# Three more tiles of row buffer, transposes over six tiles, and column products with the basis as weights, in a two-layer spectral filter

## The chip, the cores and the metric

The kernel runs on one core of a Trainium2 chip. Its engines run side by side and meet only at semaphores: TensorE (PE, with its weight loads shown apart as PEld), VectorE (DVE), ScalarE (ACT), GpSimd (POOL) and SyncE (SP), which here issues the DMAs. The metric is device time in microseconds (us) of one execution, as the median of several.

## What is computed

`x` has 8 images of 256 x 256 pixels with 64 channels in f32, 16.8 MB each. Two layers follow one another:

```python
x = x + _L0_conv_ref(_gn(x), L0_conv_w_real, L0_conv_w_imag)   # modes 0..11 x 0..11 of fft2, real part of ifft2
x = x + _L1_conv_ref(_gn(x), L1_conv_kernel_re, L1_conv_kernel_im)   # modes -16..15 x 0..16 of rfft2
```

`_gn` takes off the mean and divides by the deviation of each pair of channels over an image. `_L0_conv_ref` keeps 12 x 12 Fourier modes, multiplies each by a 64 x 64 complex matrix and transforms back; `_L1_conv_ref` does so for 32 x 17 modes with its own matrices. All is linear but for the norms, so the kernel needs the low modes of each image and the sums of squares, and need not form the intermediate image.

## The kernel before

It has three stages. **Forward** (to about 450 us of the profile): each image is read once and gives its 17 x 17 low modes and its channel sums of squares. **Mixing** (to about 620 us): norms from the modes, both layers' channel matrices. **Inverse** (the rest): each image is read again, the filter's output is added, and the sum is written.

The change is in the forward stage. The tensor `ring` holds one whole image in 8 slots, each of two of the 16 tiles (`TILES`); a tile is 8 columns of each half of the width (`WT`, `WF`). SP loads slot s of image b (`load_x`, L272) when the products of that slot of image b-1 are done (`rows_done`, L287) and, at slots 0 and 4 only, when VectorE has taken the statistics of that half of image b-1 (`stats_done`, L289). VectorE's `statistics` (L738) does an image in two halves of 32 instructions (L744), each after its four slots have landed.

TensorE does four things for an image:

- `row_product` (L352), 16 per image: the row basis (34 columns: 17 modes, cosine and sine) as weights, 512 pixel-channels moving, for two row halves and two width halves; the width halves go to partitions 0 to 33 and 64 to 97 of one of the banks 0 to 3. ScalarE copies a bank to `rows_f` (`store_rows`, L592).
- `turn_group` (L368), 16 per image: four transposes each, of 98 x 128 values of `rows_f` for a channel, into bank 4 or 5 by turns. ScalarE copies each group to `rows_t` (`store_turned`, L599).
- `column_mode` (L381), 17 per image: two products, 128 values of `rows_t` as weights and the column basis (34 columns) moving.
- `complex_modes` (L392): four products that join real and imaginary parts; `store_modes` (L617) puts them to `xm`.

An f32 product is two instructions on TensorE's queue in the trace, a transpose is one.

The order is written out by hand. While image b's rows are made, the rest of image b-1 is done between: four groups of transposes behind each of the row products 0 to 3, then two or three column modes behind each of 4 to 10, and the complex modes behind 12 (`forward`, L80 of TensorE's part, shown below). ScalarE's queue goes in its own order: all 16 `store_turned`, then `store_rows` of tiles 0 to 10, `store_columns`, two more rows, `store_modes`, three rows. `rows_f` has room for one image only, so its first tile may not be overwritten before the last transpose of the image before (`turned`, L591). A row product waits for the copy of the tile four before it, since there are four banks.

After image 7 the same steps are done once more with no row products between. The weights of layer 0 (`w0`, 64 x 9216 values of the real and as many of the imaginary part) are loaded into `arena`, over `rows_f` and, for their last eighth, over `rows_t`: L297, seven eighths after the last transpose and the rest after the last column mode. L445 is the first product that reads them.

Of the kernel before, what the change touches and what calls it, by code (L numbers as in the profile page):

```python
# [27 lines left out]
P = 128  # L28
HT = H // P
# [13 lines left out]
WT = 8  # L43
# [14 lines left out]
QGROUPS = -(-HB // QG)  # L58
PIECES = 2
# [21 lines left out]
EARLY, EARLY_W = columns([("rows", HT * HB), ("cols_in", WF * 2 * NR), ("turn", P), ("flip", P),  # L81
# [12 lines left out]
def constants():  # L94
# [12 lines left out]
    put(early, EARLY, "cols_in", basis.reshape(WF, P, NR, 2).transpose(1, 0, 3, 2))  # L107
# [27 lines left out]
def spectral_layers(nc, x, w_re, w_im, k_re, k_im, early_c, late_c, back_c, out):  # L135
    ctx = ExitStack()
    with ctx:
# [62 lines left out]
        tmp, at1 = part(at1, L0 * B)  # L200
        w0v = w0.rearrange("p (o f) -> p o f", f=L0)
# [39 lines left out]
        cols_done, cols_stored = sem("cols_done"), sem("cols_stored")  # L241
        modes_done, modes_stored = sem("modes_done"), sem("modes_stored")
# [25 lines left out]
        def _(sp):  # L268
# [72 lines left out]
        def _(pe):  # L341
            row_basis = const("rows").rearrange("p (ht k) -> p ht k", ht=HT)
            column_basis = const("cols_in").rearrange("p (wf qn) -> p wf qn", wf=WF)
# [13 lines left out]
            def turn_group(b, g, first):  # L357

                if g == 0:
                    pe.wait_ge(rows_stored, b * TILES + TILES)  # L360
                if not first:
                    pe.wait_ge(turn_stored, b * GROUPS + g - 1)
                    if g < 2:
                        pe.wait_ge(modes_stored, b * 2)
                elif g >= 2:
                    pe.wait_ge(turn_stored, g - 1)
                for j in range(CG):
                    last = nc.tensor.transpose(banks[:, 4 + g % 2, j * P:j * P + HALVES], rows_f[:, g * CG + j, :],  # L368
                                               const("ident", HALVES)[:, 0:HALVES])
                last.then_inc(turned, 1)  # L370

            def column_mode(b, m, first):

                if m == 0:
                    pe.wait_ge(turn_stored, b * GROUPS + GROUPS)
                    if not first:
                        pe.wait_ge(cols_stored, b * 2)
                high, at = m // ML, m % ML * 2 * NR
# [4 lines left out]
                if m == MR - 1:  # L383
                    last.then_inc(cols_done, 1)

            def complex_modes(b):

                pe.wait_ge(cols_stored, b * 2 + 2)
                for minus, mats in ((0, ("ident", "turn")), (1, ("flip", "flipturn"))):
                    for q in range(2):  # L390
                        src = cols_fv[:, q, 16:0:-1, :] if minus else cols_fv[:, q, 0:16, :]
                        last = nc.tensor.matmul(banks[:, 4 + minus, 0:MODES // 2], const(mats[q]), src,  # L392
# [8 lines left out]
            def forward(b, first):  # L401
                for t in range(TILES):
                    row_product(b, t)
                    if t < 4:
                        for g in range(4 * t, 4 * t + 4):
                            turn_group(b - 1, g, first)
                    elif t < 11:
# [559 lines left out]
```

## Time and profile before

| | |
|---|---|
| Median of 3 runs (lowest, highest) | 1289.88 us (1283.23, 1294.89) |
| The profiled execution, its time | 1282.44 us |
| Its span, first to last instruction | 1280.6 us |
| Mean granted TensorE clock | 0.873 of full |
| Busy: PE, PEld, DVE, ACT, POOL | 83%, 49%, 58%, 35%, 1% |
| HBM read, written | 275.26 MB, 134.22 MB |

Busy shares are means over three stages with different limits. The page also gives the busy share in 40 slices of 32 us; the forward stage is the first 14. The traces' times are counted from the start of the span. The profiled execution is 7.4 us below the median of the three runs.

### The profile page before, as it was taken

The numbers are of one execution on the slowest core, as the hardware profiler recorded it, in microseconds if no ns is written. First come the engines' busy times: TensorE is split into PE (matmuls) and PEld (weight loads), VectorE is DVE, ScalarE is ACT, GpSimd is POOL, SyncE is SP. The second block draws the span as 40 slices with busy tenths as digits, with TensorE's granted clock in tenths as the row PEclk, the third lists the DMA queues.
The fourth block names the chain that finished last, engine by engine and source line by source line (L and its number), as shares of the span: only waits on it lengthen the run. The fifth ranks groups of instructions, "written<-read, shape, count | busy, mean of one in ns | idle before, by whom it ended". The sixth has DMA issues, their size and how long they took to land.

```text
span 1280.6 us, 24273 instructions
## 1 busy us (share of the span) xinstructions
PE 1060.8 (83%) x9298; PEld 623.9 (49%) x9298; DVE 736.6 (58%) x1288; ACT 441.9 (35%) x568; POOL 9.5 (1%) x6
## 2 busy tenths in 40 slices
PE   5799989999999887999899898878777778777870
PEld 1243444434434776999745554434444444343430
DVE  1989889888684014444267776545455465544460
ACT  2346455454564311444424241323212223122200
POOL 0000000000000002000000000000000000000000
PEclk9999999999999587999679997787978789778875
DMA  9999999999860512555059999999999999999998
GB/s 352 372 371 391 382 362 374 374 337 350 307 258 0 116 33 79 152 164 164 2 202 386 397 414 410 417 420 420 396 411 415 406 416 389 413 399 402 416 402 337
DMA packets 136931, 410.01 MB, mean 320 GB/s; under 512 B 7232, under 2 KB 42176, under 8 KB 136768
## 3 DMA queue, kind: packets, MB, share of 16 engines
q1 hardware_dynamic: 136896, 409.50, 83.8%
q8 instruction: 27, 0.44, 0.1%
q14 instruction: 8, 0.07, 0.0%
HBM read 275.26 MB, written 134.22 MB: 320 GB/s over the span
## 4 chain that ended last, share of the span: by engine, by line
PE 50%; SPq 20%; DMA 18%; ACT 3%; DVE 3%; issue 2%; DVEq 0%; ACTq 0%
PE banks L352 17%; DMA out<-ring 13%; SPq L319 10%; SPq L275 10%; PE banks L550 6%; PE banks L381 6%; PE banks L491 5%; DMA ring<-in_x 4%; PE banks L368 4%; PE banks L536 3%; PE banks L474 3%; PE banks L445 2%; ACT arena L599 2%; PE banks L392 1%; DVE ring L929 1%
## 5 line engine op out<-in xcount | busy, mean ns | idle before, releaser
L929 DVE TENSOR_TENSOR ring<-ring,banks 128x512 f32<-128x512 f32 x512 | 322.8, 683 | 274.1 <-DMA ring<-in_x 167.3
L550 PE MATMUL banks<-z,back 64*128 64x512 f32 x1024 | 356.7, 753 | 115.8 <-DVE ring L929 97.0
L744 DVE BATCH_NORM_STATS2 arena<-ring 128x6 f32<-128x512 f32 x512 | 305.8, 680 | 79.5 <-DMA ring<-in_x 79.5
L352 PE MATMUL banks<-ring,early 128*34 128x512 f32 x1024 | 251.2, 625 | 34.6 <-DMA ring<-in_x 22.2
L702 ACT COPY z<-banks 128x512 f32<-128x512 f32 x128 | 131.7, 1029 | 393.9 <-PE banks L536 393.9
L550 PEld LDWEIGHTS banks<-z,back 64*128 64x128 f32 x1024 | 137.7, 218 | 195.7 <-DVE ring L929 144.2
L536 PEld LDWEIGHTS banks<-back,qs 64*34 64x34 f32 x4096 | 132.5, 118 | 110.0 <-issue 108.2
L592 ACT COPY arena<-banks 98x512 f32<-98x512 f32 x128 | 131.3, 1062 | 153.2 <-PE banks L352 153.2
L536 PE MATMUL banks<-back,qs 64*34 64x64 f32 x4096 | 152.6, 231 | 1.6 <-ACT qs L694 1.6
L352 PEld LDWEIGHTS banks<-ring,early 128*34 128x34 f32 x1024 | 54.7, 115 | 159.0 <-issue 122.3
L381 PEld LDWEIGHTS banks<-early,arena 128*128 128x128 f32 x544 | 71.6, 209 | 45.6 <-issue 44.6
L599 ACT COPY arena<-banks 128x272 f32<-128x272 f32 x128 | 70.9, 634 | 53.3 <-PE banks L368 52.8
L381 PE MATMUL banks<-early,arena 128*128 128x34 f32 x544 | 77.2, 296 | 0.7 <-ACT arena L599 0.7
L368 PE MATMUL banks<-late,arena 98*128 98x98 f32 x512 | 65.2, 270 | 12.4 <-ACT arena L599 11.1
L368 PEld LDWEIGHTS banks<-late,arena 98*128 98x128 f32 x512 | 49.4, 148 | 47.0 <-issue 23.4
L491 PE MATMUL banks<-arena 128*64 128x64 f32 (+3 forms) x1088 | 69.5, 222 | 0.0
L491 PEld LDWEIGHTS banks<-arena 128*64 128x64 f32 x1088 | 66.3, 138 | 4.1 <-issue 0.2
L694 ACT COPY qs<-banks 34x512 f32<-34x512 f32 (+1 forms) x40 | 37.9, 988 | 38.9 <-PE banks L520 38.9
L860 DVE TENSOR_TENSOR arena<-xm,small 128x128 f32<-128x128 f32 x34 | 9.9, 292 | 52.6 <-PE banks L491 52.6
L474 PE MATMUL banks<-late,arena 128*128 128x128 f32 x272 | 38.9, 288 | 1.0 <-ACT arena L659 1.0
L665 ACT COPY arena<-banks 128x512 f32<-128x512 f32 x34 | 21.3, 626 | 48.6 <-PE banks L474 47.4
L520 PEld LDWEIGHTS banks<-late,early 64*34 64x34 f32 x272 | 23.2, 115 | 29.4 <-issue 29.2
(88 smaller groups left out, 369.6 us busy)
## 6 DMA issues: line engine op xcount, KB each, us to landing
ring<-in_x SPq DMA_DIRECT2D x240, 1024.0 KB, 13.4
out<-ring SPq DMA_DIRECT2D x128, 1024.0 KB, 17.2
arena<-in_L_conv_kernel_re SPq DMA_DIRECT2D x34, 256.0 KB, 2.7
arena<-in_L_conv_kernel_im SPq DMA_DIRECT2D x34, 256.0 KB, 3.1
arena<-in_L_conv_w_real SPq DMA_DIRECT2D x1, 2016.0 KB, 12.8
arena<-in_L_conv_w_imag SPq DMA_DIRECT2D x1, 2016.0 KB, 22.0
early<-in_early_c SPq DMA_DIRECT2D x1, 676.0 KB, 12.9
arena<-in_L_conv_w_real SPq DMA_DIRECT2D x1, 288.0 KB, 8.4
```

Source lines behind the costliest of these rows:

```text
L275: sp.dma_start(xs[:, s, ht].rearrange("p wf w c -> p wf (w c)"), src).then_inc(x_loaded[s], 16)
L319: sp.dma_start(dst, xs[:, s, ht].rearrange("p wf w c -> p wf (w c)")).then_inc(stored[s], 16)
L352: last = nc.tensor.matmul(banks[half * HALF:half * HALF + HB, t % 4], row_basis[:, ht], xs[:, t // 2, ht, half, (t % 2) * WT:(t % 2 + 1) * ...
L368: last = nc.tensor.transpose(banks[:, 4 + g % 2, j * P:j * P + HALVES], rows_f[:, g * CG + j, :], const("ident", HALVES)[:, 0:HALVES])
L381: last = nc.tensor.matmul(banks[:, 6 + high, at:at + 2 * NR], rows_t[:, i * 2 * C:(i + 1) * 2 * C], column_basis[:, half], start=(half == ...
L491: last = nc.tensor.matmul(banks[0:C, 6 + i, a * 2 * B:(f + 1) * 2 * B], ktv[:, i, f], xstv[:, i, a:f + 1], start=True, stop=True)
L536: last = nc.tensor.matmul(banks[half * HALF:half * HALF + HB, ZBANKS[n % 4], c * PW:(c + 1) * PW], qsv[0:KROWS, zg * ZG + c, :], inverse_b ...
L550: nc.tensor.matmul(banks[:, 4 + t % 4, :], inverse_basis("rows", half, ht * P, P), zv[half * HALF:half * HALF + KROWS, j % 2, w_at:w_at + ...
L592: nc.scalar.copy(rows_f[:, :, t * WT:(t + 1) * WT].rearrange("k c w -> k w c"), banks[0:HALVES, t % 4, :].rearrange("k (w c) -> k w c", c= ...
L702: nc.scalar.copy(zg_view[:, j % 2, zg * ZG:(zg + 1) * ZG, :], banks[:, ZBANKS[n % 4], :].rearrange("p (o w) -> p o w", o=ZG)).then_inc(z_s ...
L744: last = nc.vector.bn_stats(bnv[:, hf, g, :], xpos[:, hf, g])
L929: v.tensor_tensor(dst, dst, banks[:, 4 + t % 4, :].rearrange("p (w c) -> p w c", c=C), ALU.add).then_inc(added, 1)
```

## The change

1. **More room for rows.** `rows_f` gets three more tiles (`EXTRA`), 152 columns for 128. Images with an even number lie at tiles 0 to 15 of it, odd ones at tiles 3 to 18 with their first three tiles at 16 to 18, so that tiles 0 to 2 of an image never overwrite what is still to be transposed. For odd images the transposed columns are rotated, and a second, rotated column basis makes up for it. The loop over images now has two images in its body.
2. **Transposes spread and on four banks.** Their groups stand behind row products 0 to 5 as 3, 3, 3, 3, 2, 2 and go to banks 4 to 7 by turns. ScalarE copies tiles 0 to 2 in between, and tiles 3 to 5 after the last group.
3. **Column products the other way round.** The column basis (34 columns) is the weights, and `rows_t` moves: a piece of one mode (128 wide, 2 products) and two pieces of eight modes (512 wide, two column tiles, 4 products each), behind row products 7, 8 and 9. ScalarE copies each to the new `cols_t`. 17 transposes of 34 x 128 turn them back (behind row product 11), and `store_back` does what `store_columns` did. The complex modes go behind product 13, on banks 6 and 7.
4. **`w0` in one go** after the last transpose. VectorE clears banks 4 to 7 as well at the start.

```diff
+EXTRA = 3
+TURN_TILES = [3, 3, 3, 3, 2, 2]
+TURN_BANKS = 4
+PIECE_TILES = (1, 2, 2)
+PIECE_WIDTH = (2 * C, BANK, BANK)
+PIECE_START = (2 * BANK, 0, BANK)
+PIECE_BANKS = (5, 6, 7)
+PIECES_AT, BACK_TURN_AT, MODES_AT = (7, 8, 9), 11, 13
...
-        rows_f, at = part(0, C * WH, HALVES)
+        rows_f, at = part(0, C * (WH + EXTRA * WT), HALVES)
...
+        cols_t, at = part(at, ML * 2 * C, HALVES)
...
-            over_rows = C * WH // L0
-            for a, e, used, count in ((0, over_rows, turned, B * GROUPS), (over_rows, C, cols_done, B)):
-                sp.wait_ge(used, count)
-                for rows, w in ((slice(0, C), w_re), (slice(C, P), w_im)):
-                    sp.dma_start(w0v[rows, a:e], w.rearrange("c o m n -> c o (m n)")[:, a:e]).then_inc(w0_loaded, 16)
+            sp.wait_ge(turned, B * GROUPS)
+            for rows, w in ((slice(0, C), w_re), (slice(C, P), w_im)):
+                sp.dma_start(w0v[rows], w.rearrange("c o m n -> c o (m n)")).then_inc(w0_loaded, 16)
...
-                if not first:
-                    pe.wait_ge(turn_stored, b * GROUPS + g - 1)
-                    if g < 2:
-                        pe.wait_ge(modes_stored, b * 2)
-                elif g >= 2:
-                    pe.wait_ge(turn_stored, g - 1)
+                if g >= TURN_BANKS:
+                    pe.wait_ge(turn_stored, b * GROUPS + g - TURN_BANKS + 1)
...
-                for half in range(WF):
-                    i = half * MR + m
-                    last = nc.tensor.matmul(banks[:, 6 + high, at:at + 2 * NR], rows_t[:, i * 2 * C:(i + 1) * 2 * C],
-                                            column_basis[:, half], start=(half == 0), stop=(half == WF - 1))
...
+                for half in range(WF):
+                    for tile in range(PIECE_TILES[i]):
+                        a = half * HB * C + tile * ML * 2 * C + PIECE_START[i]
+                        last = nc.tensor.matmul(banks[tile * HALF:tile * HALF + HB, PIECE_BANKS[i], 0:w],
+                                                column_basis[:, odd, half], rows_t[:, a:a + w],
+                                                start=(half == 0), stop=(half == WF - 1))
...
+                        last = nc.tensor.transpose(to, cols_t[k, at:at + 2 * C], late[k, k])
...
-                if reused and t == 0:
+                if reused and t == EXTRA:
                     act.wait_ge(turned, b * GROUPS)
...
             nc.vector.memset(banks[:, 0:4, :], 0.0).then_inc(banks_cleared, 1)
+            nc.vector.memset(banks[:, 4:8, :], 0.0).then_inc(banks_cleared, 1)
```

How the instructions move, at three places. First TensorE's queue in the forward stage, before, from the last group of transposes behind row product 3 to the column modes behind product 6 (L352 row products, L368 transposes, L381 column modes):

```order
L368 MATMUL banks<-late,arena 128x98 [waits turn_stored]
L368 MATMUL banks<-late,arena 128x98 x3
L352 MATMUL banks<-ring,early 34x512 [waits rows_stored,x_loaded2]
L352 MATMUL banks<-ring,early 34x512 x3
L381 MATMUL banks<-early,arena 128x34 [waits turn_stored]
L381 MATMUL banks<-early,arena 128x34 x3
L352 MATMUL banks<-ring,early 34x512 [waits rows_stored,x_loaded2]
L352 MATMUL banks<-ring,early 34x512 x3
L381 MATMUL banks<-early,arena 128x34 x6
```

And in the change, from the last product of the first piece to row product 11, with the pieces (L398) and the 17 transposes back (L415) (L369 is the row product):

```order
L398 MATMUL banks<-arena,early 34x128
L369 MATMUL banks<-ring,early 34x512 [waits rows_stored,x_loaded4]
L369 MATMUL banks<-ring,early 34x512 x3
L398 MATMUL banks<-arena,early 34x512 x4
L369 MATMUL banks<-ring,early 34x512 [waits rows_stored,x_loaded4]
L369 MATMUL banks<-ring,early 34x512 x3
L398 MATMUL banks<-arena,early 34x512 x4
L369 MATMUL banks<-ring,early 34x512 [waits rows_stored,x_loaded5]
L369 MATMUL banks<-ring,early 34x512 x3
L369 MATMUL banks<-ring,early 34x512 [waits rows_stored,x_loaded5,cols_stored]
L369 MATMUL banks<-ring,early 34x512 x3
L415 MATMUL banks<-late,arena 128x34 x17
```

The 34 column products of seven places have become ten products at three places and 17 transposes at one.

Second, ScalarE's queue at the start of image 1, before (L592 copies rows, L599 copies transposes):

```order
L599 COPY arena<-banks 128x4x68 [waits turned] x16
L592 COPY arena<-banks 98x8x64 [waits turned,rows_done]
L592 COPY arena<-banks 98x8x64 [waits rows_done] x10
L608 COPY arena<-banks 128x9x2x17 [waits cols_done]
L608 COPY arena<-banks 128x8x2x17
```

and in the change, at the same image (L640 copies rows, L647 copies transposes, L656 the first piece):

```order
L647 COPY arena<-banks 128x4x68 [waits turned] x3
L640 COPY arena<-banks 98x8x64 [waits rows_done]
L647 COPY arena<-banks 128x4x68 [waits turned] x3
L640 COPY arena<-banks 98x8x64 [waits rows_done]
L647 COPY arena<-banks 128x4x68 [waits turned] x10
L640 COPY arena<-banks 98x8x64 [waits turned,rows_done]
L640 COPY arena<-banks 98x8x64 [waits rows_done] x4
L656 COPY arena<-banks 34x128 [waits cols_done]
```

The copy of rows that waits for the last transpose was the image's first and is now its fourth, behind the copies of all groups.

Third, SP's queue after the last image, from the loop's end to the first matrices of layer 1 (L303), before:

```order
L284 COMPARE_AND_BRANCH
L297 DMA arena<-in_L_conv_w_real 64x8064 [waits turned]
L297 DMA arena<-in_L_conv_w_imag 64x8064
L297 DMA arena<-in_L_conv_w_real 64x1152 [waits cols_done]
L297 DMA arena<-in_L_conv_w_imag 64x1152
L303 DMA arena<-in_L_conv_kernel_re 128x4x128 [waits y0_done]
```

and in the change (L314 loads `w0`, L320 the matrices):

```order
L303 COMPARE_AND_BRANCH
L314 DMA arena<-in_L_conv_w_real 64x9216 [waits turned]
L314 DMA arena<-in_L_conv_w_imag 64x9216
L320 DMA arena<-in_L_conv_kernel_re 128x4x128 [waits y0_done]
L320 DMA arena<-in_L_conv_kernel_im 128x4x128
```

The last eighth of `w0` no longer waits for the column products, and goes with the rest.

## Rows read from the trace of the kernel before

**Rows 1.** The page: busy in 40 slices of 32 us, tenths.

```profile
PE   5799989999999887999899898878777778777870
DMA  9999999999860512555059999999999999999998
```

**Rows 2.** Chain that ended last, 0 to 480 us: start, duration, engine, line.

```profile
57.08 1.91 PE banks L352 x8
...
101.58 2.07 PE banks L392 x8
...
111.83 1.02 PE banks L368 x8
...
367.83 1.03 PE banks L368 x8
...
371.89 1.03 PE banks L368 x8
...
386.87 1.84 PE banks L352 x8
388.71 1.46 PE banks L381 x12
...
410.95 5.30 PE banks L352 x24
```

**Rows 3.** Timeline, 306 to 341 us: start, duration, engine, line [idle before].

```profile
316.45 1.02 PE L368 MATMUL banks<-late,arena 98*128 98x98 f32 x8 [0.37 <-ACT arena L599]
...
329.21 1.08 ACT L599 COPY arena<-banks 128x272 f32<-128x272 f32 x2 [0.18 <-PE banks L368]
330.10 3.91 ACT L592 COPY arena<-banks 98x512 f32<-98x512 f32 x4
331.20 3.36 PE L352 MATMUL banks<-ring,early 128*34 128x512 f32 x8 [1.56 <-ACT arena L592]
```

**Rows 4.** Stretch of 1 us: PE, PEld, DVE, ACT, POOL busy, PEclk, DMA share, GB/s.

```profile
331.00:332.00 1.00, 0.80 (x2) 0.20 (x4) 1.00 (x3) 1.00 (x3) 0.00 (x0) 0.50 1.01 381
```

**Rows 5.** Timeline of VectorE: statistics of second halves, images 0, 5 and 6.

```profile
50.62 19.08 DVE L744 BATCH_NORM_STATS2 arena<-ring 128x6 f32<-128x512 f32 x32 [2.63 <-DMA ring<-in_x]
...
275.07 19.26 DVE L744 BATCH_NORM_STATS2 arena<-ring 128x6 f32<-128x512 f32 x32 [3.62 <-DMA ring<-in_x]
...
326.50 19.22 DVE L744 BATCH_NORM_STATS2 arena<-ring 128x6 f32<-128x512 f32 x32 [6.23 <-DMA ring<-in_x]
```

**Rows 6.** Page, groups: busy, mean ns of one | idle before.

```profile
L520 PEld LDWEIGHTS banks<-late,early 64*34 64x34 f32 x272 | 23.2, 115 | 29.4 <-issue 29.2
L665 ACT COPY arena<-banks 128x512 f32<-128x512 f32 x34 | 21.3, 626 | 48.6 <-PE banks L474 47.4
```

**Rows 7.** Timeline, 368 to 470 us: after the last row product.

```profile
417.34 0.89 PE L368 MATMUL banks<-late,arena 98*128 98x98 f32 x8 [1.11 <-ACT arena L592]
...
422.43 1.29 ACT L599 COPY arena<-banks 128x272 f32<-128x272 f32 x2 [0.34 <-PE banks L368]
...
429.62 0.54 SPq L297 DMA_DIRECT2D arena<-in_L_conv_w_real  x1
...
430.29 14.72 PE L381 MATMUL banks<-early,arena 128*128 128x34 f32 x68 [0.70 <-ACT arena L599]
...
445.82 1.27 PE L392 MATMUL banks<-arena,late 128*128 128x272 f32 x2 [0.80 <-ACT arena L608]
...
458.86 11.40 PE L445 MATMUL banks<-arena 128*64 128x64 f32 x101
```

**Rows 8.** Stretch in the last column modes, columns as in rows 4.

```profile
438.00:445.00 7.00, 7.00 (x33) 6.87 (x33) 0.00 (x0) 0.00 (x0) 0.00 (x0) 0.50 1.06 221
```

**Rows 9.** Timeline of TensorE, 10 to 56 us: row products that wait for landings.

```profile
39.08 3.63 PE L352 MATMUL banks<-ring,early 128*34 128x512 f32 x16 [1.49 <-DMA ring<-in_x]
...
50.54 5.33 PE L352 MATMUL banks<-ring,early 128*34 128x512 f32 x16 [2.71 <-DMA ring<-in_x]
```

**Rows 10.** Page, DMA issues: KB each, us to landing.

```profile
arena<-in_L_conv_w_imag SPq DMA_DIRECT2D x1, 2016.0 KB, 22.0
```

More of the change, by code:

```diff
@@ L58 @@
 QGROUPS = -(-HB // QG)
+EXTRA = 3
+TURN_TILES = [3, 3, 3, 3, 2, 2]
+TURNS_OF = [range(sum(TURN_TILES[:t]), sum(TURN_TILES[:t + 1])) for t in range(TILES)]
+TURN_BANKS = 4
+PIECE_MODES = BANK // (2 * C)
+COLUMN_PIECES = 3
+PIECE_TILES = (1, 2, 2)
[3 more added lines that the diff above has]
+PIECES_AT, BACK_TURN_AT, MODES_AT = (7, 8, 9), 11, 13
 PIECES = 2
@@ L78, in columns @@
     return out, at
[L81 removed]
+EARLY, EARLY_W = columns([("rows", HT * HB), ("cols_in", 2 * WF * 2 * NR), ("turn", P), ("flip", P),
                           ("flipturn", P), ("minus_j", P), ("place_re", P), ("place_im", P), ("place_conj", P),
@@ L367, in turn_group, with column_piece @@
                 for j in range(CG):
-                    last = nc.tensor.transpose(banks[:, 4 + g % 2, j * P:j * P + HALVES], rows_f[:, g * CG + j, :],
+                    last = nc.tensor.transpose(banks[:, 4 + g % TURN_BANKS, j * P:j * P + HALVES],
+                                               rows_f[:, g * CG + j, odd * EXTRA * WT:odd * EXTRA * WT + WH],
                                                const("ident", HALVES)[:, 0:HALVES])
                 last.then_inc(turned, 1)
-            def column_mode(b, m, first):
-                if m == 0:
+            def column_piece(b, odd, i):
+                if i == 0:
@@ new lines, in column_piece, with may_turn_back, turn_back, pairs @@
+                last.then_inc(cols_done, 1)
+            def may_turn_back(b, pieces):
+                pe.wait_ge(cols_stored, b * COLUMN_PIECES + pieces)
+            def turn_back(b, waits):
+                def pairs(m0, m1):
+                    for m in range(m0, m1):
+                        tile = m // ML
+                        at = (m - tile * ML) * 2 * C
+                        k = slice(tile * HALF, tile * HALF + HB)
+                        to = banks[:, 5, 2 * C + (m - ML) * 2 * NR:2 * C + (m - ML + 1) * 2 * NR] if tile else \
+                            banks[:, 4, m * 2 * NR:(m + 1) * 2 * NR]
+                        last = nc.tensor.transpose(to, cols_t[k, at:at + 2 * C], late[k, k])
+                    return last
+                if waits:
+                    may_turn_back(b, 2)
+                pairs(ML - 1, ML)
+                pairs(0, PIECE_MODES)
+                pairs(ML, ML + PIECE_MODES)
+                if waits:
+                    may_turn_back(b, COLUMN_PIECES)
+                pairs(PIECE_MODES, ML - 1).then_inc(back_turned, 1)
+                pairs(ML + PIECE_MODES, MR).then_inc(back_turned, 1)
@@ L399, in _, with forward @@
                 row_product(0, t)
-            def forward(b, first):
+            def forward(b, odd, first):
                 for t in range(TILES):
+                    if t == BACK_TURN_AT:
+                        may_turn_back(b - 1, COLUMN_PIECES)
                     row_product(b, t)
[L404 to L407, printed above, removed]
-                        for m in range((t - 4) * 5 // 2, min((t - 3) * 5 // 2, MR)):
-                            column_mode(b - 1, m, first)
-                    elif t == 12:
+                    for g in TURNS_OF[t]:
+                        turn_group(b - 1, 1 - odd, g, first)
+                    if t in PIECES_AT:
+                        column_piece(b - 1, 1 - odd, PIECES_AT.index(t))
+                    if t == BACK_TURN_AT:
+                        turn_back(b - 1, False)
+                    if t == MODES_AT:
@@ L411, in forward @@
                         complex_modes(b - 1)
             pe.wait_ge(consts_loaded, 32)
-            forward(1, True)
-            with pe.Fori(2, B) as b:
-                forward(b, False)
+            pe.wait_ge(banks_cleared, 2)
+            forward(1, 1, True)
+            with pe.Fori(1, B // 2) as bb:
+                for odd in range(2):
+                    forward(2 * bb + odd, odd, False)
             for g in range(GROUPS):
-                turn_group(B - 1, g, False)
-            for m in range(MR):
-                column_mode(B - 1, m, False)
+                turn_group(B - 1, 1, g, False)
@@ L421, in _ @@
+            for i in range(COLUMN_PIECES):
+                column_piece(B - 1, 1, i)
+            turn_back(B - 1, True)
             complex_modes(B - 1)
             pe.wait_ge(sumsq_done, B)
-            pe.wait_ge(cols_stored, 2 * B)
+            pe.wait_ge(back_stored, 2 * B)
             for b in range(B):
-                last = nc.tensor.matmul(banks[0:G, 6, b:b + 1], sumsqv[:, b, :], const("ones"), start=True, stop=True)
+                last = nc.tensor.matmul(banks[0:G, 4, b:b + 1], sumsqv[:, b, :], const("ones"), start=True, stop=True)
```

104 lines of the change are left out of this document (61 added, 43 removed).

## The prediction

> **What bounds the kernel now.** I began with the page's busy slices [rows 1]: TensorE is at 8 or 9 tenths from the second slice to the 13th, while the DMA engines fall to nothing in the 13th. So the forward stage ends on TensorE, alone, some 40 us after the last landing of x. All of the change that can matter lies before 460 us; later stages are left as they are, and I cost them at nothing. They start with other data and other waits, and nothing in them knows when the stage ended.
>
> Next the chain of waits [rows 2]. The reader is to see one pattern seven times over: the first transposes behind row product 0 are at 111.83 and at 367.83 us, five images apart, so an image takes (367.83 - 111.83)/5 = 51.2 us. The chain of these images is TensorE's own line almost throughout. Its parts are: a row product in a series takes 5.30/3 = 1.77 us, 1.84 with another kind of work behind it; the step from one turned tile to the next is 371.89 - 367.83 = 4.06 us; 12 instructions of column modes take 1.46, 0.122 each; the complex modes 2.07.
>
> The timeline shows the holes [rows 3]. Between the first and the second pair of groups TensorE waits 0.37 us for ScalarE, since there are two banks. After the fourth tile it waits 1.56 us: ScalarE copies rows 0 to 3 only behind the 16th group. And the row product after that hole takes 3.36 us for 1.91, because the granted clock is 0.50 there, the 1.2 GHz level, while TensorE had stood still for the microsecond before [rows 4].
>
> The parts add up: 16 row products 28.3, 12 changes of work at 0.07 (1.84 - 1.77) 0.8, 16 groups at (4.06 - 1.84 - 0.37)/4 = 0.46 give 7.4, 68 column instructions 8.3, modes 2.1, four short waits 1.5, the long one 1.6, the slow clock 1.4: 51.4 against 51.2 measured.
>
> Last, VectorE's timeline, for the next bound [rows 5]. The statistics of second halves begin at 50.62 (image 0) and 275.07 (image 5): 44.9 us an image, each time after a wait for a landing. From 275.07 to 326.50 it is 51.4: by then the loads wait for TensorE's row products. So loads and statistics alone go at 44.9 us.
>
> **The change, part by part.** *Spread transposes, four banks, three more tiles.* The 0.37 us waits go: a group now waits for the copy of four groups before. The 1.56 us wait goes too: rows 0 to 2 are copied between the groups. What is late next is tile 3, copied after group 15, which row product 7 waits for. ScalarE does four row copies in 3.91 us [rows 3], 0.97 each, and a group copy in about 0.6. In the turned tiles it has at most 1.0 + 3 x 0.6 = 2.8 us of work per 3.3 us of TensorE's. The last group's copy ends 0.7 us after its transposes and tile 3's at 1.7, under row product 6 (1.77). I cost that wait at 0.1 us, at nothing in the sum; uncovered it is a rival. With no hole the slow clock goes as well. Worth 1.5 + 1.6 + 1.4 = 4.5 us an image.
>
> *Column products.* Out: 68 instructions, 8.3 us. In: each of the two wide pieces is a row product in form (34 columns of weights, 512 moving, two column tiles), 1.77 us; the piece of one mode is four instructions of 128 columns, at the complex modes' 2.07/8/272 = 0.95 ns a column 0.12 each, 0.5. If two tiles at once did not hold for this data, a 512-wide instruction would be 0.49 and a piece 3.9, so the pieces are 4.0 to 8.3; they have the row product's form, so 4.0. The 17 transposes back have no row of their size. Their weights are 128 columns as in the column modes, 0.122 each, which I take: 2.1. Bounds: 0.115 for the 34-column load of the 64-channel transposes [rows 6], and 14.72/68 = 0.217 for column modes at the slow clock [rows 7]: 2.0 to 3.7. Changes of work: 11 for 12. Worth 8.3 - 6.1 + 0.1 = 2.3. ScalarE gets three more copies (about 0.6 each [rows 6], 128 x 512 in 0.63); it idles through the column tiles, and the copies have a row product between them and their reader. VectorE's clearing of banks 4 to 7 lies in its first wait for x: nothing. If that cover were gone it would cost 1.8 once. Branches and the larger loop body: nothing, as TensorE's queue runs ahead.
>
> So TensorE needs 51.4 - 4.5 - 2.3 = 44.6, summed anew 44.7. From 57.08, image 1's first product, seven images end at 57.08 + 7 x 44.7 = 370.0. **The data bound** stands next to it: 50.62 + 7 x 44.9 = 364.9 for image 7's last landing, and two row products, 368.4. The two run in step, with tiles 0 to 3 heavier than a slot's landing and 14 and 15 lighter, and each can hold up the other; for this I add 1.5 us. Rows end at 371.5, before 410.95 + 5.30 = 416.25: **-44.7 us**.
>
> The trace shows 16.8 MB in 44.9 us, 374 GB/s. The Trainium skill, "DMA: Bandwidth & Descriptors", section "Where 436 GB/s comes from", puts the limit of HBM traffic for one core at about 358 GB/s, by which an image takes 46.9 us and the rows end at 382, 11 us later than my sum. The trace of this kernel is already above that rate over five images, so the measured rate stands.
>
> *After image 7.* The 16 groups ran alone from 417.34 to 429.62, 12.3 us, at 1.29 us for two copies plus 0.34 wait [rows 7]. With four banks the waits go; groups cost 0.46 at full clock, 0.64 at half: 7.4 to 10.3. I take 10, as the clock was at half here: **-2.3**. The column part then took 430.29 to 445.82. Now it is 4.0 us of pieces at full clock, 7.8 at half (3.36 for a slow row product), the last piece's copy 0.6, which nine transposes cover, eight more, and the store: some 7 to 12 us for 15.5. This hits a new bound. `w0` is issued with the last transpose, at 429.62 before. The seven eighths landed 22.0 us after the second issue [rows 10], 22.6 after the last transpose; the last eighth, 0.59 MB at 221 GB/s [rows 8], adds 2.7: 25.3. L445 began at 458.86, 29.2 after. TensorE's own chain now needs 29.2 - 4 = 25 at half clock and some 20 at full, so the landing decides or ties: **-3.7**, and the rest of the column gain in this tail is lost.
>
> **The sum.** 44.7 + 2.3 + 3.7 = 50.7. The profiled execution's 1282.4 becomes 1231.7. It was 7.4 us below the median of its runs, and nothing here touches that offset, so the forecast of the median is 1289.9 - 50.7 = **1239 us**. A measurement tells about 1% from no change, 13 us.
>
> **Rivals.** *1. The clock still falls.* For: the one fall in each image comes in the transposes' stretch [rows 3, 4], and transposes now run over six tiles and behind product 11; TensorE, in step with the loads, will also wait for landings, and a wait of 2.71 us is followed by two products in 5.33 for 3.63 us. Against: waits of 1.49 us bring no fall [rows 9]; transposes take 1.4 of 3.3 us of a tile where they took 1.85 of 4.06. Price: 1.5 us a fall, one in each image 44.7 + 1.5, rows end at 380.5, 9 us later: 1248. The Trainium skill, "TensorE: Matmul & The Clock Gate", section "Part 4: PE-mode transpose", says that the full clock does not engage for transposes; by it, this rival is what happens. The stretch of four turned tiles at full clock speaks against it, the tail after image 7 for it.
>
> *2. The wait moves* from row product 4 to 7. ScalarE is late by 1.6 us or more because of ten group copies without a row copy between them and then three row copies; with the slow clock behind it 3.0 us an image. Rows end at 57.08 + 7 x 47.7 = 391: 1259.
>
> *3. Pieces or transposes back cost their upper bounds*, for changes between tile shapes or no overlap: 44.7 + 4.3 + 1.6 = 50.6, rows end at 411, with the tail's 6 us: about 1279. Against: the one change of shape that the trace shows, from row products to transposes, costs 0.07.
>
> *4. Slower.* In step with the loads, TensorE waits at every slot, each wait long enough for the clock to fall. The point is (51.2 - 44.7)/1.5 = 4.3 falls an image; at eight, one a slot, an image takes 56.7, rows end at 454, with the tail 1290 + 38 - 6 = 1322. Against: slots land every 5.6 us, and the row products alone between them leave 1.49 us waits, which cost nothing [rows 9]; now other work fills them.
>
> *5. It does not do what it says*: the loads stay 51 us apart, released by something other than TensorE, and nothing is gained. Against: they went at 44.9 before TensorE's lag reached them [rows 5]. Below the forecast there is little: the sum without the friction and with a full clock after image 7 is 1235.
>
> **Chances.** Forecast 0.62, rival 1 0.18, rival 2 0.10, rival 3 0.05, rival 4 0.02, no gain at all 0.03. The range takes in the forecast, its offset of 7.4 either way at the lower end, and rivals 1 and 2: 1227 to 1259. Faster by over 1% (under 1277) 0.94: the forecast, rivals 1 and 2, and 0.04 of rival 3, which mostly stays below its upper bounds. Within 1% 0.04: the rest of it and no gain. Slower 0.02.
>
> **What would show it.** Second-half statistics still 44.9 us apart up to image 7, the last near 365; the first transposes of images 44.7 to 45.5 apart; pieces in 1.8 us; 17 transposes in 2.1; no wait over 0.3 us at row product 7, and PEclk full through the images; TensorE waiting for `in_x` rather than for ScalarE; L445 waiting for `w0`'s landing. I would be wrong by the transposes' clock, by a late ScalarE, or by loads that slow down once TensorE no longer lags behind them.

## The result and the profile after

| | before | change |
|---|---|---|
| Median of 4 runs (lowest, highest) | 1287.14 us (1283.23, 1294.89) | 1227.09 us (1221.34, 1228.87) |
| The profiled execution, its span | 1282.44, 1280.6 us | 1221.34, 1219.5 us |
| Mean granted TensorE clock | 0.873 | 0.881 |

The ratio is 0.9519, 95% interval 0.9459 to 0.9578. In a second measurement (below) it is 0.9582, 0.9564 to 0.9601, or -54 us on 1283.8. The forecast was 0.9605 (1239 on 1289.88): right in direction and place, too small by 3 to 11 us. 1227 is the very edge of the range, and 0.9519 of this measurement's own 1287.14 (1225) lies below it. Of the 12 us between 1239 and 1227.09, 2.7 are the kernel before: a fourth run took its median from 1289.88 to 1287.14.

The page of the change, the slices of 30 us each that answer to [rows 1]:

```profile
PE   5699999999996869997898987788788767877760
PEclk9999999999999879997799987878778788888785
DMA  9999999999986035550499999999999999999998
```

The last load of x and the last row product now lie close together, at the end of slice 12 and the start of slice 13; the DMA's 6 in slice 13 is `w0`. The chain of waits for images 3 to 5 (start, duration, what):

```profile
163.06 15.23 DVE arena L807 x26
178.29 0.21 issue
178.50 3.65 DVE arena L807 x6
182.35 0.54 SPq L294
183.07 8.88 DMA ring<-in_x
...
192.08 1.91 PE banks L369 x8
...
224.97 1.87 PE banks L369 x8
...
233.09 19.03 DMA ring<-in_x
252.25 15.27 DVE arena L807 x26
```

Where before TensorE's line stood alone [rows 2], the chain now goes in most images from statistics (L807) to SyncE's issue (L294), to the landing of x, to the next statistics. In image 4 it goes through TensorE's products instead, which end at 226.84; the statistics of that image's first half end at 226.75, so the two are level. In the second trace of the change (below) images 2 to 6 hang on statistics and loads throughout. Image 7 is TensorE's in both. VectorE's timeline, second halves of images 0, 1 and 7, as in [rows 5]:

```profile
49.10 19.07 DVE L807 BATCH_NORM_STATS2 arena<-ring 128x6 f32<-128x512 f32 x32 [1.37 <-DMA ring<-in_x]
93.51 19.08 DVE L807 BATCH_NORM_STATS2 arena<-ring 128x6 f32<-128x512 f32 x32 [1.23 <-DMA ring<-in_x]
...
361.85 19.16 DVE L807 BATCH_NORM_STATS2 arena<-ring 128x6 f32<-128x512 f32 x32 [1.87 <-DMA ring<-in_x]
```

That is (361.85 - 49.10)/7 = 44.7 us an image. TensorE's timeline in image 4 (start, duration, line, idle before), then stretches of the loop (columns as in rows 4):

```profile
192.08 1.91 PE L369 MATMUL banks<-ring,early 128*34 128x512 f32 x8 [1.80 <-DMA ring<-in_x]
193.92 1.23 PE L385 MATMUL banks<-late,arena 98*128 98x98 f32 x12
195.08 1.91 PE L369 MATMUL banks<-ring,early 128*34 128x512 f32 x8
...
211.62 1.91 PE L369 MATMUL banks<-ring,early 128*34 128x512 f32 x8 [0.28 <-ACT arena L640]
...
218.76 2.07 PE L398 MATMUL banks<-arena,early 128*34 128x512 f32 x8
220.48 3.78 PE L369 MATMUL banks<-ring,early 128*34 128x512 f32 x16
224.20 0.77 PE L415 MATMUL banks<-late,arena 34*128 34x34 f32 x17
224.90 3.63 PE L369 MATMUL banks<-ring,early 128*34 128x512 f32 x16
...
230.52 1.91 PE L369 MATMUL banks<-ring,early 128*34 128x512 f32 x8
```

```profile
190.00:235.00 45.00, 42.06 (x239) 18.07 (x237) 39.44 (x69) 33.78 (x41) 0.00 (x0) 1.00 0.96 376
367.00:376.00 9.00, 7.22 (x64) 5.77 (x64) 9.00 (x16) 8.35 (x16) 0.00 (x0) 1.00 0.00 0
```

The two holes of [rows 3] are gone, 0.28 us is left at row product 7, and the clock is full through this image. It is not in all. It fell to half in image 1, behind a wait for x of 4.39 us, and for some three microseconds each in images 3 and 6:

```profile
146.59 2.91 PE L369 MATMUL banks<-ring,early 128*34 128x512 f32 x8 [2.41 <-DMA ring<-in_x]
280.40 3.58 PE L369 MATMUL banks<-ring,early 128*34 128x512 f32 x8 [2.35 <-DMA ring<-in_x]
```

```profile
281.00:283.00 2.00, 2.00 (x8) 0.41 (x4) 2.00 (x5) 0.00 (x0) 0.00 (x0) 0.50 1.01 391
```

In image 4, from product 0 to product 14 TensorE takes 230.52 - 192.08 = 38.4 us, with two more products 42.0, and then waits for x. After image 7, the rows that answer to [rows 7]:

```profile
368.32 7.29 PE L385 MATMUL banks<-late,arena 98*128 98x98 f32 x64 [1.53 <-ACT arena L640]
375.63 0.54 SPq L314 DMA_DIRECT2D arena<-in_L_conv_w_real  x1
382.92 0.30 PEld L434 LDWEIGHTS banks<-arena,late 128*128 128x128 f32 x2 [0.96 <-ACT arena L664]
401.89 32.05 PE L492 MATMUL banks<-arena 128*64 128x64 f32 x288 [8.17 <-DMA arena<-in_L_conv_w_imag]
```

In order, the span's 61.1 us came from: rows end at 366.8 for 416.2, 49.4; the step from there to the last transpose 8.8 for 13.4, 4.6; from there to the first reader of `w0` (L492, L445 before) 26.3 for 29.3, 3.0; everything behind it 817.6 for 821.7, 4.1.

### The profile page after: what moved, and what is told of

Its sections match the earlier page's. It is cut to its first block, busy times and chain, and to the rows that moved or that the text cites. A ratio compares the mean times of both kernels' runs of the same rounds, so it can differ in the third digit from the quotient of the medians.

```text
span 1219.5 us, 23710 instructions
## 1 busy us (share of the span) xinstructions
PE 1002.4 (82%) x9050; PEld 583.3 (48%) x9050; DVE 737.4 (60%) x1289; ACT 491.3 (40%) x592; POOL 9.5 (1%) x6
## 4 chain that ended last, share of the span: by engine, by line
DMA 35%; PE 27%; SPq 18%; DVE 13%; issue 2%; ACT 2%; DVEq 0%; ACTq 0%
DMA ring<-in_x 21%; DMA out<-ring 12%; SPq L294 11%; DVE arena L807 9%; SPq L336 7%; PE banks L538 6%; PE banks L597 5%; PE banks L369 4%; PE banks L583 3%; PE banks L521 3%; PE banks L492 3%; DMA arena<-in_L_conv_w_imag 2%; DVE ring L993 2%; PE banks L385 1%; PE banks L527 1%
## 5 line engine op out<-in xcount | busy, mean ns | idle before, releaser
L807 DVE BATCH_NORM_STATS2 arena<-ring 128x6 f32<-128x512 f32 x512 | 305.3, 678 | 62.2 <-DMA ring<-in_x 62.2
L369 PE MATMUL banks<-ring,early 128*34 128x512 f32 x1024 | 250.2, 613 | 36.2 <-DMA ring<-in_x 34.2
L597 PEld LDWEIGHTS banks<-z,back 64*128 64x128 f32 x1024 | 140.5, 220 | 195.2 <-DVE ring L993 142.3
L640 ACT COPY arena<-banks 98x512 f32<-98x512 f32 x128 | 179.4, 1465 | 80.9 <-PE banks L369 80.4
L369 PEld LDWEIGHTS banks<-ring,early 128*34 128x34 f32 x1024 | 66.2, 113 | 162.8 <-issue 99.6
L647 ACT COPY arena<-banks 128x272 f32<-128x272 f32 x128 | 70.1, 683 | 25.9 <-PE banks L385 25.9
L538 PE MATMUL banks<-arena 128*64 128x64 f32 (+3 forms) x1088 | 69.5, 222 | 0.0
L538 PEld LDWEIGHTS banks<-arena 128*64 128x64 f32 x1088 | 66.3, 138 | 4.1 <-issue 0.2
L385 PEld LDWEIGHTS banks<-late,arena 98*128 98x128 f32 x512 | 46.1, 144 | 41.4 <-issue 20.0
L385 PE MATMUL banks<-late,arena 98*128 98x98 f32 x512 | 55.5, 257 | 1.6 <-ACT arena L640 1.5
L757 ACT COPY qs<-banks 34x512 f32<-34x512 f32 (+1 forms) x40 | 38.4, 989 | 38.5 <-PE banks L567 38.3
L492 PE MATMUL banks<-arena 128*64 128x64 f32 (+3 forms) x288 | 32.1, 280 | 8.2 <-DMA arena<-in_L_conv_w_imag 8.2
L398 PE MATMUL banks<-arena,early 128*34 128x512 f32 (+1 forms) x160 | 37.2, 528 | 1.3 <-ACT arena L647 1.3
L492 PEld LDWEIGHTS banks<-arena 128*64 128x64 f32 x288 | 32.0, 204 | 8.9 <-DMA arena<-in_L_conv_w_imag 8.9
## 6 DMA issues: line engine op xcount, KB each, us to landing
arena<-in_L_conv_w_real SPq DMA_DIRECT2D x1, 2304.0 KB, 14.7
arena<-in_L_conv_w_imag SPq DMA_DIRECT2D x1, 2304.0 KB, 25.6
early<-in_early_c SPq DMA_DIRECT2D x1, 710.0 KB, 12.5
```

Source lines behind the costliest of these rows:

```text
L369: last = nc.tensor.matmul(banks[half * HALF:half * HALF + HB, t % 4], row_basis[:, ht], xs[:, t // 2, ht, half, (t % 2) * WT:(t % 2 + 1) * ...
L385: last = nc.tensor.transpose(banks[:, 4 + g % TURN_BANKS, j * P:j * P + HALVES], rows_f[:, g * CG + j, odd * EXTRA * WT:odd * EXTRA * WT + ...
L492: last = nc.tensor.matmul(banks[0:C, 3 + t, (a - f0) * 2 * B:(f + 1 - f0) * 2 * B], w0v[:, :, f], xs0f[:, a:f + 1], start=True, stop=True)
L538: last = nc.tensor.matmul(banks[0:C, 6 + i, a * 2 * B:(f + 1) * 2 * B], ktv[:, i, f], xstv[:, i, a:f + 1], start=True, stop=True)
L597: nc.tensor.matmul(banks[:, 4 + t % 4, :], inverse_basis("rows", half, ht * P, P), zv[half * HALF:half * HALF + KROWS, j % 2, w_at:w_at + ...
L640: nc.scalar.copy(rows_f[:, :, at * WT:(at + 1) * WT].rearrange("k c w -> k w c"), banks[0:HALVES, t % 4, :].rearrange("k (w c) -> k w c", ...
```

## The experiments

Each is the changed kernel with one edit. "Against the change" is the difference of ratios from 0.9582, on 1283.6 us. In the trace I compare with the second trace of the change: rows end at 368.7, L492 at 403.9.

**The change once more.** 

> The changed kernel itself once more. In six traces so far the time from the first product of layer 0 (the first that reads w0) to the end of the span is 817.6 to 824.4 us, whatever was changed ahead of it; the kernel before had 821.7 and the change 817.6. Theory A (the 4.1 us that the change's profiled execution gained behind that point are scatter of the later stages): ratio 0.952 to 0.957, and in this trace that time lies anywhere in 817 to 825. Theory B (the later stages gain from the change, for instance by another place of the constants in SBUF): again 817 to 818, and a ratio at or below 0.952.

Ratio 0.9582 (0.9564 to 0.9601), just above what Theory A named, and 822.3 us from L492's start to the end. Over all twelve traces of this case that time is 817.6 to 825.4, the lowest being the change's first. So the 4.1 us are scatter of the later stages, as Theory A has it. Between the two traces of the change it makes 4.7 of 6.7 us. The two ratios are 8 us apart, and about half of that comes from the runs of the kernel before (one of them took 1294.89).

**Two banks for the transposes.**

```diff
-TURN_BANKS = 4
+TURN_BANKS = 2
```

> The changed kernel with its transposes on banks 4 and 5 only, as before; all else as changed. In the trace of the change TensorE's work for an image, from row product 0 of one to that of the next with no wait for x, is 42.0 us, and the halves of x land 44.7 us apart. Theory A (the loads now bound the loop and TensorE has 2.7 us to spare; after image 7 the four banks keep TensorE without gaps and so at the full clock): with two banks a third group waits behind ScalarE's row copy (1.43 us) and a group copy (0.65), about 1.4 us in each of four tiles, so TensorE needs 47.5 us or more, the rows end near 57 + 7 x 47.5 = 390, and the 16 groups after image 7 go back from 7.3 to about 12.3 us with the granted clock at 0.5: about +28 us on the change. Theory B (the banks matter little, the room for rows is what freed the loop; the full clock after image 7 has another cause, the dense work before it): rows end below 375, the 16 groups at full clock: +0 to +10.

Ratio 0.9740 (0.9703 to 0.9776): +20 us, expected +28. Its timeline, one turned tile in the loop and the next:

```profile
206.70 0.90 PE L385 MATMUL banks<-late,arena 98*128 98x98 f32 x8
208.76 0.56 PE L385 MATMUL banks<-late,arena 98*128 98x98 f32 x4 [1.17 <-ACT arena L647]
209.25 1.91 PE L369 MATMUL banks<-ring,early 128*34 128x512 f32 x8
```

The third group waits 1.17 us in three of the four tiles and 0.37 in the fourth, where Theory A had 1.4 in each, and the time from one image's transposes (202.31) to the next's (248.93) is 46.6 us for its 47.5. Rows end at 387.6. The 16 groups after image 7 took 12.5 us, and the clock fell in them:

```profile
394.00:400.00 6.00, 5.87 (x32) 4.42 (x30) 0.00 (x0) 4.46 (x9) 0.00 (x0) 0.50 0.00 0
```

**Column products alone.** No room, no spread, two banks; the buffer keeps its length.

```diff
-EXTRA = 3
-TURN_TILES = [3, 3, 3, 3, 2, 2]
+EXTRA = 0
+ROOM = 3
+TURN_TILES = [4, 4, 4, 4]
...
-TURN_BANKS = 4
+TURN_BANKS = 2
...
-        rows_f, at = part(0, C * (WH + EXTRA * WT), HALVES)
+        rows_f, at = part(0, C * (WH + ROOM * WT), HALVES)
...
```

> The kernel before with the column products turned round and w0 in one go, but transposes as before: four groups behind each of row products 0 to 3, two banks, all row copies of the first four tiles behind the last group (the buffer keeps its 152-column rows). By the measured parts (68 column instructions 8.4 us out; pieces 0.32 + 3.43 and transposes back 0.70 in) an image takes 51.2 - 3.9 = 47.3 us, rows end at 388, the groups after image 7 take 12.3 us and the half clock is back there: about +27 us on the change, some -33 on the kernel before. If the column products were the greater part of the gain: within 10 us of the change. If they were worth only the 2.3 us an image that the prediction gave them: 49 us an image, rows end at 400.

Ratio 0.9791 (0.9770 to 0.9812): +27 us, as expected. From one image's transposes (201.75) to the next's (249.24) it is 47.5 us. So the new column products are worth 51.2 - 47.5 = 3.7 us an image in TensorE's time, where the prediction had 2.3, and seven images with them give most of the -27 us on the kernel before. The gain is net of a small loss: the longer buffer makes ScalarE's row copies slower (the last experiment), and TensorE's wait for them is 1.98 us for 1.56. One part missed: the groups after image 7 took 9.9 us, with the clock at 1.00 from 394 to 400 us.

**Spread transposes alone**, column products in the old form behind row products 6 to 12.

```diff
...
-                    if t in PIECES_AT:
-                        column_piece(b - 1, 1 - odd, PIECES_AT.index(t))
-                    if t == BACK_TURN_AT:
-                        turn_back(b - 1, False)
+                    if 6 <= t < 13:
+                        for m in range((t - 6) * 5 // 2, min((t - 5) * 5 // 2, MR)):
+                            column_mode(b - 1, 1 - odd, m)
...
```

The parts left out bring `column_mode` back, change ScalarE's copies and banks to match, and put the complex modes behind row product 14.

> The change with its column products in the old form: 34 products, two or three modes behind each of row products 6 to 12, modes behind 14; room for three more tiles, four banks and the spread transposes kept, w0 in one go. By the measured parts TensorE needs 42.0 + 8.4 - 4.5 = 45.9 us, just above the loads' 44.7: rows end near 57 + 7 x 46 = 379, and the column products after image 7 take 8.3 us at full clock, hidden by w0's landing: about +12 us on the change. If the loads bound both: +0 to +3. If the clock falls in the long stretch of weight loads with 34 columns: two or three us an image more, +25.

Ratio 0.9677 (0.9654 to 0.9701): +12 us, as expected. Image to image it is 248.51 - 202.52 = 46.0 us, with no wait of TensorE for ScalarE or (after the first) for x, and rows end at 381.8. After image 7 the old column products ran at half clock (0.50 from 394 to 400 us) and not at full as I had thought.

**Row copies behind the transposes**: as "column products alone", but on four banks.

> The change with four groups behind each of row products 0 to 3 and the copies of rows 0 to 3 all behind the last group, as before, but on four banks and with the new column products. TensorE stands before row product 4 for the copies: about 1.8 us, and at the slow clock behind it 1.5 more. Without the room 42.0 - 0.3 + 3.3 = 45.0 us an image, next to the loads' 44.7: Theory A (the loads bound, a hole of 3 us in each image is nearly hidden): +0 to +5 us on the change. Theory B (the room for rows is what made the gain): +15 or more.

Ratio 0.9596 (0.9565 to 0.9627): +1.8 us, within the interval. The hole is there and is larger than before, and it costs almost nothing, because TensorE then hardly waits for x: once, 0.31 us, in images 2 to 7, where the change waits 0.55 to 2.41 us in each. Two of the holes:

```profile
209.48 7.06 PE L370 MATMUL banks<-ring,early 128*34 128x512 f32 x32 [2.37 <-ACT arena L641]
252.78 8.76 PE L370 MATMUL banks<-ring,early 128*34 128x512 f32 x32 [2.38 <-ACT arena L641]
```

The second of these has the slow clock behind the hole, the first not; of the six it is four that have it. This edit takes back the room and the spread of the transposes together. So these two, once the banks and the column products are there, give nothing that this measurement can tell; neither was run by itself.

**Half the statistics.** Each statistics instruction reads only the first half of its pixels, so the sums of squares are not the image's.

```diff
-                        last = nc.vector.bn_stats(bnv[:, hf, g, :], xpos[:, hf, g])
+                        last = nc.vector.bn_stats(bnv[:, hf, g, :], xpos[:, hf, g, 0:SLOTS // 4 * SLOT // C])
```

> The changed kernel with each statistics instruction reading only the first half of its pixels (slots 0, 1 and 4, 5), so that the sums of squares are not the image's; waits and loads as they are. VectorE's 19.1 us for half an image should fall to some 10. Theory A (the loads are bound by their own rate): the halves still land 44.7 us apart, nothing gained. Theory B (the loop is a cycle of statistics of a half, 19.1, and the load of the same slots for the next image, 25.6 with its issue): the spacing falls until TensorE binds at 42.0, the rows end 7 x 2.7 = 19 us earlier.

Ratio 0.9414 (0.9388 to 0.9439): -22 us on the change. Its statistics and a stretch of its loop:

```profile
90.98 10.54 DVE L807 BATCH_NORM_STATS2 arena<-ring 128x6 f32<-128x256 f32 x32 [9.99 <-DMA ring<-in_x]
132.38 10.55 DVE L807 BATCH_NORM_STATS2 arena<-ring 128x6 f32<-128x256 f32 x32 [10.36 <-DMA ring<-in_x]
```

```profile
105.00:150.00 45.00, 44.72 (x260) 19.70 (x259) 22.07 (x67) 35.77 (x43) 0.00 (x0) 1.00 1.03 409
```

Halves now land 41.2 us apart (second halves from 49.18 to 337.46 in seven images) at 409 GB/s, with TensorE busy throughout. So the change's 44.7 is no rate of the DMA but the cycle of Theory B; below it lie the DMA's own 16.8 MB / 409 GB/s = 41 us and TensorE's 42. They are near each other, but the trace parts them. From image 2 to 7 TensorE waits for x nowhere, and its row products 7, behind the one short wait that is left in an image, are 41.9 us apart:

```profile
116.69 1.91 PE L369 MATMUL banks<-ring,early 128*34 128x512 f32 x8 [0.28 <-ACT arena L640]
158.56 1.91 PE L369 MATMUL banks<-ring,early 128*34 128x512 f32 x8 [0.28 <-ACT arena L640]
```

With the statistics halved, TensorE ends the rows again, at 348.6.

**w0 in pieces by turns**: eight DMAs of 16 output channels, real and imaginary.

```diff
+            for a in range(0, C, 16):
+                for rows, w in ((slice(0, C), w_re), (slice(C, P), w_im)):
+                    sp.dma_start(w0v[rows, a:a + 16], w.rearrange("c o m n -> c o (m n)")[:, a:a + 16]
+                                 ).then_inc(w0_loaded, 16)
```

> The changed kernel with w0 loaded in eight DMAs of 16 output channels, real and imaginary part by turns, after the same wait; L492 waits for all eight. In the change the two DMAs land 25.6 us after the second issue, and L492 waits 8.2 us for them. Theory A (the two long transfers run one after the other, each to 64 partitions, at 221 GB/s; by turns they fill both halves of the partitions and come near the 374 GB/s of x): landing in 14 to 18 us, L492's wait is gone, -8 us. Theory B (the rate is set by something else, the 64-partition rows or HBM): landing at 25 us as now, 0.

Ratio 0.9567 (0.9541 to 0.9593), not to be told from the change; L492 starts 24.8 us behind the last transpose for 26.3, and waits 6.3 us. Theory A falls.

**w0 from two queues.**

```diff
+            sp.dma_start(w0v[0:C], w_re.rearrange("c o m n -> c o (m n)")).then_inc(w0_loaded, 16)
...
+            act.dma_start(w0v[C:P], w_im.rearrange("c o m n -> c o (m n)")).then_inc(w0_loaded, 16)
```

> The changed kernel with the real part of w0 issued by SyncE and the imaginary one by ScalarE's queue, each after the last group. One after the other they moved 200 to 220 GB/s, by turns in pieces of 16 channels 212 to 240. Theory A (a transfer reaches only 64 partitions and so half of the ways into SBUF, and one queue works its transfers in order, so both halves are never filled at once): from two queues they run side by side, landing in 14 to 16 us instead of 25.6, L492 waits for nothing, -8 us on the change. Theory B (the rate is that of something both share): 25 us, no gain.

Ratio 0.9601 (0.9574 to 0.9628). The two ran side by side, 23.0 and 25.5 us to landing for 14.7 and 25.6, and together no faster: Theory B. So 4.7 MB take 25 to 26 us from the first issue, 180 to 190 GB/s, where x gets 409. What sets this is open: no run wrote `w0` with transfers that reach all 128 partitions, as those of x do.

**w0 early**: the same pieces, each pair as soon as the groups of transposes that it overwrites are done.

```diff
             for a in range(0, C, 16):
+                sp.wait_ge(turned, (B - 1) * GROUPS + (a + 16) // CG)
```

> The changed kernel with w0 in four pairs of DMAs of 16 output channels, each pair after the fourth, eighth, 12th and 16th group of image 7's transposes, whose part of the row buffer it overwrites. Theory A (what is left behind image 7 hangs on w0's landing at 190 to 220 GB/s and on nothing else; 4.7 MB need 22 to 25 us from the first issue): the first issue comes 5.4 us earlier (12 groups at 0.45), so L492 starts at about 19 us behind the last transpose instead of 25 to 26, its wait of 6 to 8 us shrinks to 0 or 1, and the kernel is 5 to 7 us faster than the change: median near 1223, ratio 0.953. Theory B (loads over the buffer during the transposes slow TensorE's reads, or the chain behind it has another late step): 0 to 2 us.

Median 1224.27, ratio 0.9548 (0.9523 to 0.9573) against the change's 0.9582: about -4 us, with intervals that overlap a little. In the trace the step is plain:

```profile
375.65 0.54 SPq L315 DMA_DIRECT2D arena<-in_L_conv_w_real  x1
PE banks L494 <- DMA arena<-in_L_conv_w_imag: 1.0, 1, 1.0
```

The first issue comes 5.5 us before the last transpose (381.11), the wait is 1.0 us for 7.8, and the reader starts 19.3 us behind the last transpose for 26.3: -7.0. The rows of this trace end at 372.5 for 368.7, ahead of anything that the edit touches, which hides 3.8 of it. That it is faster than the change as a whole is likely and not shown: the change's first measurement had 0.9519.

**A row of 153**: one more, unused, column in the row buffer.

```diff
-        rows_f, at = part(0, C * (WH + EXTRA * WT), HALVES)
+        rows_f, at = part(0, C * (WH + EXTRA * WT + 1), HALVES)
```

> The changed kernel with 153 columns for a channel in the row buffer, one of them unused. ScalarE's row copy took 1.06 us with 128 columns (512 bytes between neighbours that it writes) and 1.43 to 1.47 with 152 (608 bytes). If it is the stride as such, anything off 512 costs: 1.43 again. If it is how strides meet the memory's width, the odd stride of 612 bytes is another value, below 1.2 or above 1.6. TensorE hardly waits for these copies, so the time moves by under 2 us.

One run, 1230.99 us, which tells no change. ScalarE's copy, in the page's groups of the change and of this kernel:

```profile
L640 ACT COPY arena<-banks 98x512 f32<-98x512 f32 x128 | 179.4, 1465 | 80.9 <-PE banks L369 80.4
```

```profile
L640 ACT COPY arena<-banks 98x512 f32<-98x512 f32 x128 | 142.5, 1166 | 108.9 <-PE banks L369 108.7
```

1465 ns on average with 608 bytes from one written value to the next, 1166 with 612, 1062 with the 512 of before. So it is not that any stride off 512 costs 1.43; why 608 costs more than 612 is open.

## Why the prediction was right in mechanism and wrong in size

*What bounds the kernel, and what bounds it next*: right. The forward stage ended on TensorE, and the loads took over. 44.9 us an image was predicted, 44.7 and 45.0 measured. The prediction left open what the 44.9 is made of; half the statistics showed that it is statistics of a half plus the load of the same slots, not a rate. Five stretches of 45 us of that run moved 409 to 410 GB/s. The sentence from the Trainium skill, "DMA: Bandwidth & Descriptors", section "Where 436 GB/s comes from" (about 358 GB/s as the limit of HBM traffic for one core), does not hold for this kernel, which runs on one core.

*The end of the rows*, the step that failed: 44.7 us were predicted for it, 49.4 and 47.5 measured. The sum was 57.08 + 7 x 44.7 + 1.5 = 371.5, with 44.7 us as TensorE's need in each of the seven images and 1.5 us of friction with the loads. The chain of the change enters image 7 with its first landing and stays on TensorE from there (start, duration, what):

```profile
316.74 7.87 DMA ring<-in_x
324.73 1.91 PE banks L369 x8
...
363.23 3.58 PE banks L369 x16
```

The six images before ran at the pace of the loads, and brought TensorE to image 7 at 324.73 and, in the second trace, at 326.49, for 57.08 + 6 x 44.7 = 325.3. That part held, though by luck in part: the 44.7 was worked out for TensorE and came true for the loads. What was wrong is TensorE's own need, 42.0 us for 44.7, which the last image shows (366.8 - 324.7), and the friction, which did not come. Together they are 4.2 of the 4.7 us in the first trace; in the second they are 4.0, and 1.2 us of later landings take some of it back.

*Column products* hold more than half of TensorE's missing 2.7 us. Pieces: 3.4 + 0.3 for 4.0. Transposes back: 17 in 0.70 us, 0.041 each, for 0.122 and 2.1. The row I took was the column modes', whose weights are also 128 columns, and its lower bound of 0.115 was too high. Both move 34 columns as well, so the columns moved do not explain the difference. They differ in that one is a product and the other a transpose, and in the weights' depth of 128 and 34 rows; no run parts the two. The groups of 98 columns are the rest: 1.16/12 = 0.097 a transpose, 0.39 us a group for 0.46. The loop gained little from all this, as the loads bind at 44.7, and only the last image got it; it is why TensorE has 2.7 us to spare, why my 1.5 us of friction was too much, and why a 2.4 us hole costs next to nothing.

*Spread transposes, four banks, room*: right that both holes go, and the slow clock behind them. The 0.1 us at row product 7 was 0.28, since row copies take 1.43 us for 0.97: I had taken their price from the shorter buffer, and the change's own longer rows made them slower. In the attribution the room got too much: with the holes back (copies behind the transposes) the kernel loses 1.8 us, with two banks 20.

*After image 7*, the second step that failed: 2.3 us were predicted and 4.6 measured. I took 10 us for the groups since the clock had been at half there. On four banks it stayed full, and they took 7.3 us in both traces. Two banks brought back 12.5 us and the half clock; but the column products alone, with two banks as well, kept the full clock. Banks explain the waits. What else the fall needs is open.

*w0*: right. Landing 25.6 us behind the issue (25.3 behind the last transpose predicted, 26.3 to L492 measured), 8.2 us of TensorE's wait, 3.0 us gained for 3.7, and the column gain in this tail lost.

The rivals. Of the first, half came true. The clock did not fall for the transposes: the stretch from 190 to 235 us has 1.00 with 64 transposes in it, and so do the 16 groups alone after image 7. That goes against the Trainium skill, "TensorE: Matmul & The Clock Gate", section "Part 4: PE-mode transpose", which says that the full clock does not engage for transposes. But it fell behind waits for landings, as this rival also said: in images 3 and 6 of the first trace after 2.41 and 2.35 us, and in images 4 and 5 of the second after 2.02 and 2.14 us, while another wait of 2.14 there and all the shorter ones brought none. Such a fall costs TensorE 1.6 to 1.7 us, less than it has to spare. The wait of the second rival moved to row product 7, but at 0.28 us. The third rival's upper bounds were not reached. The fourth, a fall at every slot, did not come, since TensorE waits for x once or twice in an image.

By sizes: 49.4 and 47.5 for 44.7 at the end of the rows, 4.6 for 2.3 at the groups, 3.0 for 3.7 at `w0`, which is 57.0 in the first trace and 55.0 in the second for 50.7. The rest of the first result's 61, 4.1 us, is scatter of the later stages.

## What to carry to other kernels

When a term takes an engine off the critical path, look at once for the cycle behind it (here load, statistics, release, load) and at its parts, for it, not the engine's own sum, sets what the next microsecond is worth. Do not price a transpose from a product's row, even where columns moved and width of the weights agree: here it was three times too high. And when a hole is about to be filled, ask whether the next bound would have hidden it: taking back the banks cost 20 us and taking back the column products 12, while taking back the room for rows and the spread cost nothing that shows.

## What the runs showed of the hardware that was not expected

- 17 transposes of 34 x 128 in f32 in 0.70 us, 0.041 us each, against 0.097 for 98 x 128, and against 0.122 for an instruction of the column modes, which moves 34 columns too.
- ScalarE's copy of 98 x 512 f32 from PSUM took 1.06, 1.47 and 1.17 us with 512, 608 and 612 bytes between the values it writes.
- x loads at 409 GB/s when nothing holds them up, while `w0`, 64 partitions of 36,864 bytes a part, takes 25 to 26 us for its 4.7 MB (180 to 190 GB/s) from one queue or two, whole or in pieces.
- At the same place, the groups after image 7, and with the same two banks, the granted clock fell to 0.50 in one kernel (12.5 us) and stayed at 1.00 in the other (9.9 us).
